# Norms beside the feed forward, spread over three units, with logarithm and exponential behind both gelus

### What does this kernel compute?

```python
def reference(x, w_q, w_k, w_v, w_o, rail_maker, rail_up_proj, w_cproj):   # x: 16 x 2048 x 1024
    x = x + attn(_layernorm(x), w_q, w_k, w_v, w_o)      # causal, 16 heads of 64
    x = x + ffn(_layernorm(x), rail_maker, rail_up_proj, w_cproj)
    return x

def _layernorm(x, axis=-1, eps=1e-5):
    m = jnp.mean(x, axis=axis, keepdims=True)
    v = jnp.var(x, axis=axis, keepdims=True)
    return (x - m) / jnp.sqrt(v + eps)

def ffn(x, rail_maker, rail_up_proj, w_cproj):
    xr = x.reshape(b, t, 64, 16)
    y = jnp.einsum('btri,hrij->bthrj', xr, rail_maker)
    z = jnp.einsum('bthrj,hrkj->bthrk', y, rail_up_proj)
    h = jax.nn.gelu(z.reshape(b, t, -1), approximate=False)
    return h @ w_cproj.T                                  # 16384 -> 1024
```

### What was edited?

The sum of the casts goes from ahead of chunk 7 of the norm's own unit to ahead of chunk 0 of the next; the squares follow the add of chunk 0, in place of the add of chunk 7 before it. The sum of squares and the variance go from chunk 2 to chunk 5. On ScalarE the mean comes out ahead of the two gelus, and the logarithm and exponential come behind them. All norms now subtract and multiply in the unit after that, one chunk of the norm behind each add; before, the norms for the feed forward itself did so in the unit of the variance, two chunks behind each of four adds.

```diff
 # TensorE, for u in range(NU): for ec in range(NCH):
-                    if ec == 2 and u - 1 in FF_NORMS[s]:
+                    if ec == 0 and u - 1 in FF_NORMS[s]:
+                        norm_sum(FF_NORMS[s][u - 1], False)
+                    if ec == 5 and u - 1 in FF_NORMS[s]:
                         norm_sum(FF_NORMS[s][u - 1], True)
                     if ec == 4 and u + 1 < NU:
                         rail(s, u + 1, 0)
                     if ec == 6 and u + 1 < NU:
                         rail(s, u + 1, 1)
-                    if ec == 7 and u in FF_NORMS[s]:
-                        norm_sum(FF_NORMS[s][u], False)
 # ScalarE, for u in range(NU):
                 if u - 1 in FF_NORMS[s]:
-                    rstd(FF_NORMS[s][u - 1])
+                    mean_out(FF_NORMS[s][u - 1], lbank, l_mean)
                 if u in FF_NORMS[s] and FF_NORMS[s][u][1] == 1:
                     for c in range(NCH):
                         cast(FF_NORMS[s][u], c)
                 if u + 1 < NU:
                     gelus(s, u + 1, 0)
                     gelus(s, u + 1, 1)
-                if u in FF_NORMS[s]:
-                    mean_out(FF_NORMS[s][u], lbank, l_mean)
+
+                if u - 1 in FF_NORMS[s]:
+                    rstd(FF_NORMS[s][u - 1])
 # VectorE, for u in range(NU): for ec in range(NCH): behind the add of the chunk
-                    if ec == 2 and u - 1 in FF_NORMS[s]:
+                    if ec == 0 and u - 1 in FF_NORMS[s]:
+                        squares(FF_NORMS[s][u - 1])
+                    if ec == 5 and u - 1 in FF_NORMS[s]:
                         variance(FF_NORMS[s][u - 1], lbank, l_var)
-                    if 3 <= ec < 7 and u - 1 in FF_NORMS[s] and FF_NORMS[s][u - 1][1] == 1:
-                        normed(FF_NORMS[s][u - 1], 2 * (ec - 3), 2)
-                    if u - 2 in FF_NORMS[s] and FF_NORMS[s][u - 2][1] == 0:
+                    if u - 2 in FF_NORMS[s]:
                         normed(FF_NORMS[s][u - 2], ec, 1)
-                if u in FF_NORMS[s]:
-                    squares(FF_NORMS[s][u])
```

### Where does the old version spend its time?

One profiled execution on the slowest core, in us unless ns is written; L12 is line 12 of the kernel. 1 busy time (PEld: TensorE's weight loads), 2 busy tenths in 40 slices (PEclk: granted clock), 3 DMA queues, 4 the chain that ended last, 5 costly groups with the idle time before them and its releaser, 6 DMA issues.

```text
span 3136.4 us, 44593 instructions; the slowest of 8 cores (3130.7 to 3136.4 us)
## 1 busy us (share of the span) xinstructions
PE 2986.3 (95%) x15936; PEld 1257.8 (40%) x15936; DVE 1510.0 (48%) x2465; ACT 1432.1 (46%) x1973; POOL 288.7 (9%) x307
## 2 busy tenths in 40 slices
PE   5889999999999999999999999999999999999999
PEld 2433333333443444444443333333344444444444
DVE  5556556564454443333335655656633333333333
ACT  5578888552223322222217888875322222222222
POOL 2322222000000000000012222210000000000000
PEclk9999999999999999999999999999999999999999
DMA  4687767302212120010071001011010100100102
GB/s 119 88 108 85 86 87 115 61 27 80 95 41 81 68 68 27 28 54 28 28 217 29 11 13 20 11 41 54 1 54 27 54 28 27 54 28 28 54 28 108
DMA packets 41412, 177.28 MB, mean 57 GB/s; under 512 B 4274, under 2 KB 4404, under 8 KB 35252
## 3 DMA queue, kind: packets, MB, share of 16 engines
q0 software_dynamic: 8560, 49.55, 12.8%
q1 hardware_dynamic: 32644, 124.89, 11.4%
HBM read 206.15 MB, written 53.48 MB: 83 GB/s over the span
## 4 chain that ended last, share of the span: by engine, by line
PE 86%; DVE 5%; issue 3%; ACT 3%; DMA 1%; POOL 0%; DVEq 0%; SPq 0%; POOLq 0%; ACTq 0%
PE psA L579 36%; PE psF L579 18%; PE psF L382 8%; PE psA L466 8%; PE psS L439 6%; PE psF L388 4%; PE psF L412 3%; PE psS L488 2%; PE psF L393 1%; DMA stg<-xt 1%; ACT pt L644 1%; PE psF L503 1%; DVE stg L775 1%; DVE ln L869 1%; DVE xbuf L906 1%
## 5 line engine op out<-in xcount | busy, mean ns | idle before, releaser
L579 PE MATMUL psA<-hT,wff 128*128 128x512 bf16 x5472 | 1258.5, 380 | 3.7 <-DVE xbuf L906 3.7
L662 ACT ACTIVATE hT<-psS 128x2048 bf16<-128x2048 f32 x256 | 480.8, 1878 | 1282.9 <-PE psS L488 1282.8
L906 DVE TENSOR_TENSOR xbuf<-xbuf,psA 128x512 f32<-128x512 f32 x684 | 469.6, 688 | 717.2 <-PE psA L579 717.2
L644 ACT ACTIVATE pt<-psS,bias 128x512 bf16<-128x512 f32 (+3 forms) x1280 | 714.6, 629 | 158.9 <-PE psS L439 148.3
L579 PEld LDWEIGHTS psA<-hT,wff 128*128 128x128 bf16 x5472 | 522.8, 98 | 653.2 <-issue 52.2
L579 PE MATMUL psF<-hT,wff 128*128 128x512 bf16 x2720 | 646.7, 381 | 0.6 <-DVE xbuf L906 0.6
L906 DVE TENSOR_TENSOR xbuf<-xbuf,psF 128x512 f32<-128x512 f32 x340 | 233.8, 688 | 389.8 <-PE psF L579 389.8
L579 PEld LDWEIGHTS psF<-hT,wff 128*128 128x128 bf16 x2720 | 259.8, 98 | 323.1 <-issue 24.1
L466 PE MATMUL psA<-pt,vs 128*128 128x512 bf16 (+3 forms) x1280 | 335.8, 353 | 17.7 <-DVE pt L831 12.4
L439 PE MATMUL psS<-qs,ks 64*128 64x512 bf16 (+3 forms) x1280 | 231.7, 358 | 6.4 <-ACT pt L644 6.1
L844 DVE RECIPROCAL dt<-dt 128x128 f32<-128x128 f32 x256 | 226.9, 923 | 6.3 <-ACT dt L655 5.5
(11 more groups left out here) (73 smaller groups left out, 1290.7 us busy)
## 6 DMA issues: line engine op xcount, KB each, us to landing
wff<-wcpb SPq DMA_DIRECT2D x32, 2048.0 KB, 8.6
wcpb<-wcp POOLq DMA_DIRECT2D x16, 2048.0 KB, 21.4
xbuf<-xt SPq DMA_DIRECT2D x16, 1024.0 KB, 13.4
stg<-xt SPq DMA_DIRECT2D x64, 256.0 KB, 3.7
y<-xbuf SPq DMA_DIRECT2D x64, 256.0 KB, 2.1
wk<-wqkv POOLq DMA_DIRECT2D x16, 256.0 KB, 6.5
wq<-wqkv POOLq DMA_DIRECT2D x16, 256.0 KB, 7.4
wv<-wqkv POOLq DMA_DIRECT2D x16, 256.0 KB, 4.2
```

What stands on the lines that cost most here:

```text
L579: mm = pe.matmul(cbank(u * NCH + ec), wff_of(s, g)[:, 1024 * ec + 128 * f:1024 * ec + 128 * f + 128], hT[u % 2][:, 512 * f:512 * f + 512], ...
L644: ex = act.activation(pt[T % 4][:, 512 * hh + 512 - w:512 * hh + 512], psS[:, (T % 2) * 1024 + 512 * hh + 512 - w:(T % 2) * 1024 + 512 * h ...
L662: act.activation(hT[u % 2][:, 2048 * h:2048 * h + 2048], psS[:], AF.Gelu).then_inc(gelu, 1)
L906: dve.tensor_add(xx, xx, cbank(u * NCH + ec)).then_inc(c_add, 1)
```

### How fast was the old version?

| what | us |
|---|---|
| time, median of 3 runs | 3141.76 |
| lowest of the 3 runs | 3139.69 |
| time of the profiled execution | 3137.95 |
| span of its slowest core | 3136.4 |
| TensorE matmuls busy | 2986.3 (95%) |
| VectorE busy | 1510.0 (48%) |
| ScalarE busy | 1432.1 (46%) |
| GpSimd busy | 288.7 (9%) |

### Did it help?

The kernel now needs 0.88% less time.

| | before | changed kernel |
|---|---|---|
| time, median of 8 runs each | 3139.88 us | 3109.56 us |
| ratio to before, 95% interval | | 0.9912 (0.9888 to 0.9936) |
| time of the profiled execution | 3137.95 us | 3104.97 us |
| span of its slowest core | 3136.4 us | 3103.4 us |
| granted clock, mean over each core | 0.984 to 0.988 | 0.987 to 0.991 |

The change makes the kernel 30 us faster, about 1%.

What follows compares the result with a forecast made beforehand. TensorE was taken to set the time in the feed forward, its stops going straight to the end. From 3142 us, rails 16, casts 4 and VectorE 3, less 1 for squares, gave 22 us less: 3120 us, within 3110 and 3134.

Steps and rivals of the forecast that it cites:

- no change beyond 2%: Whole kernel: time stays within 2% of before, chance 0.98; faster or slower by over 2%, 0.01 each.
- about 16 of the 17.2 us of the rails' wait: TensorE before the L488 rail matmuls: gelus put first on ScalarE remove about 16 of 17.2 us waiting.
- just fits: ScalarE, next unit's first gelu: with the table load it ends 3.7 us after its rails; second rails come after 3.9.
- "4 to 5 us" for the casts: Norms' mean sum one chunk later: most of a 3.8 us cast wait goes in later norms, as much in early ones.
- "about 3" for VectorE: L579 matmuls: second norms' products spread over a whole unit take about 3 of the 4.3 us wait on VectorE.
- The 1 us set aside for squares behind the first chunk: VectorE: 8 squares of 0.4 us stay within the three buffers; 0 to 2 us allowed, entered as 1 us lost.
- Sum: 16 + 4 + 3 - 1 = 22 us less: Whole kernel: gains from rails 16, casts 4 and VectorE 3, less 1 for squares, make 22 us less.
- The rival: VectorE falls behind its buffers by 3 us in eight norms, rails give nothing: about 3160 us; no separate chance given.

### Why was the prediction right, and what it left out?

The forecast was 22 us less, 3120 us, within 3110 to 3134; measured were 30 us less, 3109.6 us. The direction, the "no change beyond 2%" and the place of the gain were right. The size was short by a quarter, and the time lies 0.4 us below the lower end of the range; 2 of the 10 us between it and 3120 come from the base, taken as 3142 us where eight runs give 3139.9 us.

**The main cause.** Before, logarithm and exponential stood ahead of a unit's first gelu on ScalarE, with a table load on either side, and the gelu came 1.9 to 2.2 us too late for TensorE's second rail matmuls, which make the next unit's hidden channels. With that order alone changed, and the products of the norms for the feed forward itself a unit later, which it needs, the kernel took 3115.0 us, 24 of the 30 us; up to 4.3 of the 24 are the products' part. With logarithm and exponential back ahead of the gelus in the changed kernel, and the sums spread as in the change, the rails waited 61.9 us in all and the kernel was 2.1% slower than before (1.5% in the profiled execution). The order is the main cause, and the spreading helps only with it.

**That about 16 of the 17.2 us of the rails' wait go.** Right: the wait is 1.0 us.

**That the table load back to gelu "just fits" between the rails and the gelu behind them.** Right: it falls between the rails and the first gelu of the unit after the norm, and no stop appears there. In the norm unit itself there is 1.7 us more room, since the sum of squares lies between its rails: a further logarithm and two table loads put before the gelu there cost 1.3 us in eight units.

**"4 to 5 us" for the casts and "about 3" for VectorE.** The first was 3.6, the second 4.3 us; together 7.9, where 7 to 8 were forecast. That the sum fits is in part luck. The casts were said to lose most of a 3.8 us wait in the later norms and as much again in the early ones; the whole wait was at two of the norms for the next sequence, and about half of it stayed (7.1 us became 3.5 us). VectorE's wait was 1.4 to 4.3 us, depending on the core. The 1 us set aside for squares behind the first chunk was not needed: matmuls of the feed forward wait for VectorE nowhere.

**The step that failed: "Sum: 16 + 4 + 3 - 1 = 22 us less".** It adds the rails' waits, the casts, VectorE and the squares, and counts each stop of TensorE once, by its length; the clock behind the stops stands in it at nothing. The trace of before holds this second price: behind five to seven of TensorE's stops on each core, the granted clock went from full to half for 3.4 us, on four cores once for 6.8 us, and each 3.4 us cost 1.7 us more (16 matmuls in 5.31 in place of 3.62 us). In all 10.2 us were lost in this way on the slowest core before, and 1.7 us after: 8.5 us that stand in no wait of any kind. The mean clock over a core does not show it: it was 0.988 on the slowest core before and 0.987 on the slowest after. It takes the clock in windows of 5 us. That the stop itself can bring the fall, and not the norm's work around it, is shown by eight stops of 1.84 us in units without norms: 14.7 us of stops, a span longer by 24.1 us, and half clock behind two to six of the eight on each core. Why it follows one stop and not an equal one stays open. The Trainium skill ("TensorE: Matmul & The Clock Gate", section "Terms") puts the price of a throttled stretch at about its length times the share of pulses held back. The trace agrees: the windows' clocks make 3.4 us at half clock, and the matmuls in them lost 1.7 us.

**The rival.** That VectorE would fall behind with squares and products in every chunk, to 3160 us, did not happen; its wait went from 4.3 us to none.

### What carries over to other kernels?

When one engine sets the time, look behind each of its stops as well as at it: here a stop of 1.9 us could cost 3.6, and the second half shows only in the granted clock of short windows. What an engine off the critical path does between two gelus is free as long as it starts behind the gelu that somebody waits for and is over before the next one is due; move such work behind, before making it smaller. And the distance between two dependent steps on the busy engine is itself the slack: a sum put between the two rails widens it by 1.7 us.

### What did the runs show of the hardware?

- Stretches at half clock followed stops of only 1.84 and 1.94 us, yet not every such stop: two to six of eight equal stops, differing from core to core of the same execution. In the changed kernel one followed casts that stopped TensorE for 1.4 and 0.3 us, close together. The clock has two levels in the short windows, 1.00 and 0.50 (1.2 GHz in place of 2.4), and what lies between is a window that holds both.
- A table load took 1.28 us, and the logarithm began 0.01 us behind it (887.81 + 1.28, then 889.10). The Trainium skill ("ScalarE: Activation LUTs", section "What ACT_TABLE_LOAD costs") adds a drain of about 1.38 us to each switch; no such time is to be seen here, where the engine's own work was done just before or it had been idle. No load stands between logarithm and exponential (887.81 to 889.92 us), as the Trainium skill says for these two ("ScalarE: Activation LUTs", section "Table sets: the hidden batching unit").
